# Two-layer decoder with a grouped self-attention stage: the next product's first four weight parts are converted while the current product ends, instead of between the chunks of the head projection

## The chip, the cores and the metric
The kernel runs on one core of a Trainium2 chip. The metric is the device time of one execution in microseconds (us); the number given for a kernel is the median over its runs. Five engines matter: TensorE (PE, with its weight loads shown as PEld), VectorE (DVE), ScalarE (ACT), GpSimd (POOL) and SyncE (SP), whose queue issues nearly all the transfers.

## The reference
Sixteen sequences of 112 tokens with 1024 features pass through two layers. Each sub-layer adds its result to its input and normalises the sum.

```python
x = _layernorm(x + _L0_attn_ref(x, ...))     # block-masked linear layer
x = _layernorm(x + _L0_xattn_ref(x, ctx...)) # cross attention, 375 context rows
x = _layernorm(x + _L0_ffn_ref(x, ...))      # routed slots, gate
x = _layernorm(x + _L1_attn_ref(x, weight_qkv, weight_proj))
x = _layernorm(x + _L1_xattn_ref(x, ctx...))
x = _layernorm(x + _L1_ffn_ref(x, ...))      # low-rank experts, top 16
```

The change touches only the fourth line. It is a causal self attention with 8 key/value heads of width 128 and 4 query heads on each. As the array has its sequences on the first axis and the reference reads that axis as the sequence, attention runs over the 16 entries of axis 0 for each of the 112 positions:

```python
qkv = einsum('sbh,ph->sbp', tokens, weight_qkv)   # 8 groups of 4 q, 1 k, 1 v
scores = where(causal, einsum('bhsd,bhtd->bhst', q, k) * scale, min)
out = einsum('bhst,bhtd->bhsd', softmax(scores), v)
return einsum('sbe,he->sbh', out, weight_proj)
```

## The kernel before
The program is three parts: a stage over tokens (layer 0), the self attention, and a second stage over tokens (the rest of layer 1). The self attention is written by hand, engine by engine, and every engine works through its own list in order; semaphores join the lists.

**Groups and products.** The 112 positions are worked in two halves of 7 chunks (NC = 7) of 128 rows. A "group" `G` is one key/value head for one half, so there are 16 (`GROUPS`), 8 (`NKV`) to a half. Each group has three "products": `KV` (the key and value rows of the weights), `Q01` and `Q23` (two query heads each). A product is done with a seven-multiplication block scheme, and its seven steps (`OPS`) are called `B11, T1, T2, B21, T3, T4, B22`, numbers 0 to 6. Step number `n` counts through all products. Each step is 12 matmuls: every operand is split into a rounded high part and a low part, and three of the four pairings are summed.

**Where a step's weights come from.** SyncE loads quarters of the weights to `raw` (6 places). ACT makes the high part (`cast_weight`, line 1731: `raw` or `mid` to `sa_r_hi`), and POOL subtracts it to make the low part (`low`, line 1444). The parts stand in a ring of 4 places (`RING`), so the cast for step `n` waits until step `n - 4` is done (`prod_ok`). Steps T1 and T2 use sums of quarters that POOL makes in `mid`: line 1456 (`mid = a21 + a22`, needs all four quarters loaded), and after the low part of T1 line 1460 (`mid = mid - a11`). The cast of T1 waits for the first and that of T2 for the second (`mix_ok`).

**The projection.** After `Q01` of most groups comes the head projection of the group before (`hp = 1`: `project(G - 1, 1)`), and after `Q23` that of its own (`project(G, 0)`); `late_project` and `ends_half` say where this differs (the last group of a half runs both projections at its end). There are 28 projections that follow a `Q01` or `Q23` product and are not at the end of a half. For each of 7 chunks PE multiplies the probabilities with the values (`weigh`, line 1614), ACT rounds the result (`weighted`, line 1789: `sa_o_hi`), DVE makes the low part (`low_weighted`, line 1947: `sa_o_lo`), and PE multiplies with the projection weights (line 1633, 12 matmuls). The first `weigh` stands in the middle of step `B22` of the product before. The second stands at the head of `project` and waits for `o_lo` of the first; nothing else stands between on PE.

**ACT's list before.** `follow(G, pr, o)` gives ACT's work beside step `o`: copies of a bank (`keep`, line 1768), and the cast for the step four later; in a product with a projection behind it the casts of steps 3 to 6 are replaced by the two casts of the projection's own weights (`cast_head`, line 1741, at `B21` and `T3`), and the first four casts of the next product are made in `weighted`, one after each of the first four `o_hi` casts.

Of the kernel before, what the change touches and what calls it, by code (L numbers as in the profile page):

```python
# [1129 lines left out]
def self_attention(nc, io, sem, stale):  # L1130
# [13 lines left out]
    OPS, RING = 7, 4  # L1144
    KV, Q01, Q23 = range(3)

    B11, T1, T2, B21, T3, T4, B22 = range(OPS)
# [3 lines left out]
    ends_half = lambda G: G % NKV == NKV - 1  # L1151
# [55 lines left out]
    with ExitStack() as ctx:  # L1207
# [12 lines left out]
        def mixed(G):  # L1220
            first = 0 if ends_half(G) else 1
            return banks[:, first:first + 4, 0:2 * 32].rearrange("p b (j t) -> p j b t", j=2)
# [32 lines left out]
        def ring_of(G):  # L1255
            hi, lo = regions[G // NKV]
            return tuple(x[:].rearrange("p (r k n) -> p r k n", r=RING, k=HALF_KT) for x in (hi, lo))

        def heads_of(G, hp):
            own = 1 - G // NKV  # L1260
            hi, lo = regions[1 - own if ends_half(G) and hp else own]
            return tuple(x[:].rearrange("p (j n) -> p j n", j=2) for x in (hi, lo))

        def weight_source(G, pr):
            first = place[G, units(pr)[0], None, 0]
            a11, a21, a22, a12 = (raw[:, (first + i) % 6, :] for i in range(4))
            return [x.rearrange("p (k n) -> p k n", k=HALF_KT) for x in (a11, mid[:], mid[:], a12, a11, a22, a12)]
# [414 lines left out]
        def _(act):  # L1682
            def norm(m, row, signal):
                act.wait_ge(rstd_ok, m + 1)
                nc.scalar.activation(row, row, ACT.Identity, bias=nbias[:, m:m + 1], scale=rstd[:, m:m + 1]).then_inc(signal, 1)
# [16 lines left out]
            def high_parts(half, c, i=0):  # L1702
                if half and (c or i):
                    act.wait_ge(part_stored, 2 * 16 * (made(1, c, i) - made(1, 0, 0)))
                n = 0
                for o in (MAKE if half == 0 else ROUNDS[i]):
                    if o in (T1, T2, T3, T4):
                        n += 1
                        act.wait_ge(diff_ok, 4 * (NC * half + c) + (3 * i if half else 0) + n)
                    nc.scalar.copy(operand_place(half, c, o)[0], operand_source(half, c, o)).then_inc(hi_ok, 1)  # L1710

            def loaded(i):
                act.wait_ge(ld_raw[i // 2 % 3], 32 * (i // 6 + 1))

            def cast_weight(n):
                m, o = n // OPS, n % OPS
                G, pr = m // 3, m % 3
                first = place[G, units(pr)[0], None, 0]
                if o == B11:
                    loaded(first)  # L1720
                if o == B21 or o == T1:
                    loaded(first + 2)
                if o in (T1, T2):
                    act.wait_ge(mix_ok, 4 * m + o)
                if o in (T3, B22):
                    act.wait_ge(mix_ok, 4 * m + 4)
                if n >= RING:
                    act.wait_ge(prod_ok, n - RING + 1)
                if G == NKV and pr == KV and o < RING:
                    act.wait_ge(proj_ok, heads_done(G - 1, 0))  # L1730
                nc.scalar.copy(ring_of(G)[0][:, n % RING, :, :], weight_source(G, pr)[o]).then_inc(cast_ok, 1)  # L1731

            def cast_head(G, hp, j):
                if j == 0 and ends_half(G) and hp:
                    act.wait_ge(prod_ok, OPS * 3 * (G + 1))
                elif j == 0 and nth[G, hp]:
                    G0, hp0 = projects[nth[G, hp] - 1]
                    act.wait_ge(proj_ok, heads_done(G0, hp0))
                i = place[G, None, 2 * hp + j, 0]
                loaded(i)  # L1740
                nc.scalar.copy(heads_of(G, hp)[0][:, j, :],
                               raw[:, i % 6:i % 6 + 2, :].rearrange("p x n -> p (x n)")).then_inc(cast_ok, 1)

            def follow(G, pr, o):
                n = OPS * (3 * G + pr) + o
                owner = (G - 1, 1) if pr == Q01 and late_project(G) else (G, 0) if pr == Q23 else None
                if o % 2 == 0 and o < B22:
                    keep(G, pr, o // 2)
                if owner is None or o < B21:
                    cast_weight(n + RING)  # L1750
                elif o in (B21, T3):
                    cast_head(*owner, o - B21)

            def keep(G, pr, which):
                m = 3 * G + pr
                width = NV if pr == KV else NV // LEN * LATER
                if which == 0:
                    if m:
                        act.wait_ge(comb_ok, 4 * m - 1)
                    else:  # L1760
                        act.wait_ge(lo_ok, OPS * NC)
                elif which == 1:
                    if m:
                        act.wait_ge(comb_ok, 4 * m)
                else:
                    act.wait_ge(comb_ok, 4 * m + 1)
                act.wait_ge(prod_ok, OPS * m + (B11, T2, T3)[which] + 1)
                nc.scalar.copy(kept[:, which % 2, 0:width], bank_a[:, 0:width]).then_inc(kept_ok, 1)  # L1768

            def take_exp(G, hp):  # L1770
                act.wait_ge(arg_ok, 2 * G + hp + 1)
                nc.scalar.activation(ex, sm, ACT.Exp).then_inc(exp_ok, 1)
# [7 lines left out]
                                   ring[:, b, 0:P * n].rearrange("p (c d) -> p c d", c=n)).then_inc(val_ok, 1)  # L1780
                    act.drain().then_inc(ring_free[b], 1)

            def weighted(G, hp, following=None):
                store = (STORE0, STORE1)[G // NKV]
                last = ends_half(G) and hp == 1
                for c in range(NC):
                    n = NC * nth[G, hp] + c
                    act.wait_ge(pv_ok, n + 1)
                    nc.scalar.copy(o_hi[:, :, n % 2, :].rearrange("p j (b t) -> p j b t", b=4), mixed(G)).then_inc(o_hi_ok, 1)  # L1789
                    if following is not None and c < RING:  # L1790
                        cast_weight(following + c)
                    if ends_half(G) and hp == 0 and c == 1:
                        take_exp(G, 1)
                    if hp == 0 and c == 2 and late_row(G) is not None:
                        high_parts(1, late_row(G), 1)
                    if ends_half(G) and hp == 0 and c in (3, 4):
                        cast_head(G, 1, c - 3)
                    if last and c == 1 and G + 1 < GROUPS:
                        for first in range(RING):
                            cast_weight(OPS * 3 * (G + 1) + first)  # L1800
                    if last and c >= 3:
                        norm(store + c - 3, acc[:, c - 3, :], y_ok)
                if last:
                    for c in range(NC - 3, NC):
                        norm(store + c, acc[:, c, :], y_ok)
# [26 lines left out]
            for G in range(GROUPS):  # L1832
                r = late_row(G)
                for o in range(OPS):
                    follow(G, KV, o)
                    if o == T1 and late_project(G):
                        take_exp(G - 1, 1)
                    if o == T4 and r is not None:
                        norm(EARLY1 + r, late[:], norm_ok)
                for o in range(OPS):  # L1840
                    follow(G, Q01, o)
                    if o == B11 and r is not None:
                        copy_turned(1, r)
                        high_parts(1, r, 0)
                if late_project(G):
                    weighted(G - 1, 1, OPS * (3 * G + Q23))
                for o in range(OPS):
                    follow(G, Q23, o)
                    if o == B11:
                        values(G)  # L1850
                    if o == T1:
                        take_exp(G, 0)
                weighted(G, 0, None if ends_half(G) else OPS * 3 * (G + 1))
                if ends_half(G):
                    weighted(G, 1)

# [277 lines left out]
```

## Time and profile before

| | |
|---|---|
| median of 3 runs | 3300.66 us (3293.89 to 3305.06) |
| the profiled execution | 3293.89 us |
| its span, first to last instruction | 3292.1 us |
| around the span | 1.8 us |
| PE busy | 3026.7 us (92%) |
| DVE, ACT, POOL busy | 2056.6, 1620.1, 1151.7 us |
| mean granted clock of TensorE | 0.967 of full speed |

The self attention runs from about 790 to 2590 us of the span. The page cuts the span in 40 equal slices; a digit is the busy share in tenths, and PEclk is the clock granted to TensorE, in tenths. A timeline row reads: start, duration, engine, line, operation, output and inputs, and in brackets how long the engine had been idle before it and what it was released by.

### The profile page before, as it was taken

The page shows a single profiled execution, that of the slowest core. Times are in us where ns is not written, and L with a number is a line of the kernel's source. Part 1 is how long each engine was busy: PE and PEld are TensorE (multiplying, and loading weights), DVE is VectorE, ACT ScalarE, POOL GpSimd, SP SyncE. Part 2 cuts the span into 40 slices and gives each one's busy share as a digit, 9 for nine tenths or more (in the row PEclk, how much of TensorE's full clock was granted, in tenths as well). Part 3 has the DMA queues.
Part 4 walks back from the last instruction along what each step waited for, and adds up shares of the span by engine and source line. Part 5 has one row for each costly group of instructions (what it writes and reads, how often), then busy time and mean ns, then how long its engine had stood idle before and what let it go on. Part 6 is the DMA issues. An engine that isn't in the chain of part 4 may idle for free. (4 is left out here: it accounts for less than half of the span.)

```text
span 3292.1 us, 69902 instructions
## 1 busy us (share of the span) xinstructions
PE 3026.7 (92%) x26232; PEld 2524.7 (77%) x26232; DVE 2056.6 (62%) x4937; ACT 1620.1 (49%) x4162; POOL 1151.7 (35%) x1023
## 2 busy tenths in 40 slices
PE   5999999995599999999978999999999699999997
PEld 4888888873487788788867887888887578888886
DVE  6788888884555455555543445444454588888886
ACT  3787787783532333233313222222222387787774
POOL 2222222212254545454516654645544101111110
PEclk8999999996699999999998999999999799999999
DMA  9777778752012222122235221212211765555551
GB/s 277 196 184 190 189 191 200 188 128 84 30 59 76 71 81 86 64 71 91 90 124 207 73 74 66 74 52 71 78 65 52 253 164 150 150 149 149 149 144 46
DMA packets 233103, 397.94 MB, mean 121 GB/s; under 512 B 31185, under 2 KB 160817, under 8 KB 232258
## 3 DMA queue, kind: packets, MB, share of 16 engines
q1 hardware_dynamic: 229312, 391.27, 42.1%
q8 instruction: 212, 3.47, 0.5%
q10 hardware_dynamic: 3458, 2.20, 0.2%
q14 instruction: 121, 0.99, 0.1%
HBM read 296.97 MB, written 96.42 MB: 119 GB/s over the span
## 5 line engine op out<-in xcount | busy, mean ns | idle before, releaser
L1444 POOL TENSOR_TENSOR sa_r_lo<-sa_raw,sa_r_hi 128x512 fp32r<-128x512 f32 (+1 forms) x304 | 462.9, 1523 | 694.4 <-ACT sa_r_hi L1731 619.0
L750 ACT ACTIVATE L_probs<-L_masked,L_least 112x375 f32<-112x375 f32 x1024 | 627.9, 615 | 80.0 <-DVE L_least L879 76.0
L879 DVE CUSTOM_DVE_ANT_0 L_masked<-L_scores,L_nmask 112x375 f32<-112x375 f32 x1024 | 552.4, 543 | 169.9 <-PE L_scores L483 132.7
L488 PEld LDWEIGHTS L_turned<-ident_sb,L_probs 112*125 112x125 f32 x3072 | 455.7, 189 | 105.7 <-issue 47.7
L488 PE MATMUL L_turned<-ident_sb,L_probs 112*125 112x112 f32 x3072 | 525.2, 280 | 5.6 <-ACT L_probsT L745 3.5
L1579 PE MATMUL sa_banks<-both_hi,sa_r_hi 128*128 128x420 f32 (+1 forms) x1344 | 490.9, 365 | 23.9 <-DVE both_lo L1901 11.8
L1579 PE MATMUL sa_banks<-both_hi,sa_r_lo 128*128 128x420 f32 (+1 forms) x1344 | 482.7, 359 | 0.0
L1579 PE MATMUL sa_banks<-both_lo,sa_r_hi 128*128 128x420 f32 (+1 forms) x1344 | 482.5, 359 | 0.0
L1962 DVE TENSOR_TENSOR sa_acc<-sa_acc,sa_banks 128x512 f32<-128x512 f32 x448 | 306.8, 686 | 272.1 <-PE sa_banks L1633 269.3
L483 PE MATMUL L_scores<-L_krep,L_qrep 128*112 128x376 f32 x1024 | 417.0, 408 | 7.2 <-DMA L_qrep<-query_parts 5.3
L745 ACT COPY L_probsT<-L_turned 125x336 f32<-125x336 f32 x768 | 336.4, 438 | 175.1 <-PE L_turned L488 166.7
L1633 PE MATMUL sa_banks<-sa_r_hi,sa_o_hi 128*128 128x512 f32 x896 | 375.8, 419 | 6.9 <-DVE sa_acc L1962 6.9
L1633 PE MATMUL sa_banks<-sa_r_hi,sa_o_lo 128*128 128x512 f32 x896 | 355.0, 396 | 0.0
L1633 PE MATMUL sa_banks<-sa_r_lo,sa_o_hi 128*128 128x512 f32 x896 | 353.9, 395 | 0.0
L1789 ACT CAST sa_o_hi<-sa_banks 128x256 fp32r<-128x256 f32 x224 | 83.2, 371 | 468.2 <-PE sa_banks L1614 468.0
L1579 PEld LDWEIGHTS sa_banks<-both_hi,sa_r_hi 128*128 128x128 f32 x1344 | 254.0, 189 | 46.2 <-issue 28.5
L385 POOL TENSOR_TENSOR L_attn<-L_attn,L_xcur 112x512 f32<-112x512 f32 x64 | 82.3, 1286 | 586.3 <-DVEq L892 586.3
L1768 ACT COPY sa_kept<-sa_banks 128x420 f32<-128x420 f32 (+1 forms) x144 | 74.4, 517 | 412.1 <-PE sa_banks L1579 409.3
L1579 PEld LDWEIGHTS sa_banks<-both_lo,sa_r_hi 128*128 128x128 f32 x1344 | 254.1, 189 | 11.0
L1579 PEld LDWEIGHTS sa_banks<-both_hi,sa_r_lo 128*128 128x128 f32 x1344 | 253.8, 189 | 10.0
L1917 DVE TENSOR_TENSOR sa_qT<-sa_banks,sa_kept 128x420 f32<-128x420 f32 x128 | 115.2, 901 | 212.4 <-PE sa_banks L1579 160.4
L1731 ACT CAST sa_r_hi<-sa_raw 128x512 fp32r<-128x512 f32 x240 | 148.2, 621 | 175.9 <-PE sa_banks L1579 94.0
(318 smaller groups left out, 5494.1 us busy)
## 6 DMA issues: line engine op xcount, KB each, us to landing
L_qrep<-query_parts SPq DMA_DIRECT2D x256, 224.0 KB, 6.1
sa_raw<-in_wqkvU_dram SPq DMA_DIRECT2D x192, 256.0 KB, 3.2
L_krep<-ctx_parts SPq DMA_DIRECT2D x256, 188.0 KB, 4.2
sa_raw<-in_wprojU_dram SPq DMA_DIRECT2D x128, 256.0 KB, 3.0
query_parts<-L_qT_hi SPq DMA_DIRECT2D x64, 224.0 KB, 8.5
query_parts<-L_qT_lo SPq DMA_DIRECT2D x64, 224.0 KB, 9.4
L_xcur<-x SPq DMA_DIRECT2D x32, 448.0 KB, 5.1
L_val<-in_ctx_dram SPq DMA_DIRECT2D x64, 187.5 KB
```

The source lines that it names most:

```text
L483: pe.matmul(scores[0:S, (NH * t + n) % 3, 0:TP], qrep[:, gq, r, gi, :], krep[:, 4 * gq + gi, :], start=True, stop=True).then_inc(score_ok, 1)
L488: mm = pe.transpose(turned[0:TC, m % 2, S * j:S * j + S], probs[0:S, m % 4, TC * j:TC * j + TC], ident[0:S, 0:S])
L745: nc.scalar.copy(probsT[:, m % 8, :, :], turned[0:TC, m % 2, 0:TJ * S].rearrange("p (j s) -> p j s", s=S)).then_inc(copied_s, 1)
L750: nc.scalar.activation(probs[0:S, e % 4, :], masked[0:S, e % 4, :], ACT.Exp, bias=least[0:S, e:e + 1], scale=-1.0, accum_out=rsum[0:S, e:e ...
L879: v.tensor_tensor_reduce(out=masked[0:S, n % 4, :], in0=scores[0:S, (NH * t + n) % 3, 0:T], in1=nmask[0:S, :], scale=1.0, scalar=HUGE, op0 ...
L1444: p.tensor_tensor(lo, src, hi.bitcast(F32), ALU.subtract).then_inc(done, 1)
L1579: mm = pe.matmul(out_of[o][:, 0:width], a[:, n % RING, k, :], right, start=(o in opens and i == 0), stop=(i == 3 * HALF_KT - 1), skip_grou ...
L1633: mm = pe.matmul(out, a[:, j, n % 2, :], b[:, j, 512 * h:512 * h + 512], start=(i == 0), stop=(i == 5))
L1731: nc.scalar.copy(ring_of(G)[0][:, n % RING, :, :], weight_source(G, pr)[o]).then_inc(cast_ok, 1)
L1789: nc.scalar.copy(o_hi[:, :, n % 2, :].rearrange("p j (b t) -> p j b t", b=4), mixed(G)).then_inc(o_hi_ok, 1)
L1917: v.tensor_tensor(dst, src, held, ALU.add).then_inc(comb_ok, 1)
L1962: v.tensor_tensor(acc[:, c, cols], acc[:, c, cols], ring[:, b, :], ALU.add).then_inc(ring_free[b], 1)
```

## The change
`weighted` loses its casts. `follow` gets them: in a product with a projection behind it (and not the last product of a half), at step T4 it makes the cast for step `n + 2`, which is the next product's B11, and at B22 those for `n + 2`, `n + 3` and `n + 4`, which are T1, T2 and B21. So all four now stand in ACT's list ahead of the first `o_hi` cast of the projection.

```diff
             def follow(G, pr, o):
                 n = OPS * (3 * G + pr) + o
+                last = pr == Q23 and ends_half(G)
                 owner = (G - 1, 1) if pr == Q01 and late_project(G) else (G, 0) if pr == Q23 else None
...
                 elif o in (B21, T3):
                     cast_head(*owner, o - B21)
+                elif not last:
+                    cast_weight(n + 2)
+                if owner and o == B22 and not last:
+                    cast_weight(n + 3)
+                    cast_weight(n + 4)
...
-            def weighted(G, hp, following=None):
+            def weighted(G, hp):
...
-                    if following is not None and c < RING:
-                        cast_weight(following + c)
...
-                    weighted(G - 1, 1, OPS * (3 * G + Q23))
+                    weighted(G - 1, 1)
...
-                weighted(G, 0, None if ends_half(G) else OPS * 3 * (G + 1))
+                weighted(G, 0)
```

The lists of PE, DVE, POOL and SP stay as they are. Line numbers after `follow` grow: `keep` 1768 becomes 1774, `weighted` 1789 becomes 1795.

ACT's list around the projection after `Q01` of group 1, before; a row is line, operation, output and input, and the semaphores it waits for. `sa_pv_ok` is the sign of `weigh`, `sa_prod_ok` that of a step, `sa_mix_ok` that of POOL's sums:

```order
L1741 CAST sa_r_hi<-sa_raw 128x1024 [waits sa_ld_raw1]
L1789 CAST sa_o_hi<-sa_banks 128x2x128 [waits sa_pv_ok]
L1731 CAST sa_r_hi<-sa_raw 128x512 [waits sa_prod_ok,sa_ld_raw2]
L1789 CAST sa_o_hi<-sa_banks 128x2x128 [waits sa_pv_ok]
L1731 CAST sa_r_hi<-sa_mid 128x512 [waits sa_prod_ok,sa_mix_ok,sa_ld_raw0]
L1789 CAST sa_o_hi<-sa_banks 128x2x128 [waits sa_pv_ok]
L1731 CAST sa_r_hi<-sa_mid 128x512 [waits sa_prod_ok,sa_mix_ok]
L1789 CAST sa_o_hi<-sa_banks 128x2x128 [waits sa_pv_ok]
L1731 CAST sa_r_hi<-sa_raw 128x512 [waits sa_prod_ok,sa_ld_raw0]
L1789 CAST sa_o_hi<-sa_banks 128x2x128 [waits sa_pv_ok] x3
```

The same place now:

```order
L1741 CAST sa_r_hi<-sa_raw 128x1024 [waits sa_ld_raw1]
L1731 CAST sa_r_hi<-sa_raw 128x512 [waits sa_prod_ok,sa_ld_raw2]
L1731 CAST sa_r_hi<-sa_mid 128x512 [waits sa_prod_ok,sa_mix_ok,sa_ld_raw0]
L1731 CAST sa_r_hi<-sa_mid 128x512 [waits sa_prod_ok,sa_mix_ok]
L1731 CAST sa_r_hi<-sa_raw 128x512 [waits sa_prod_ok,sa_ld_raw0]
L1795 CAST sa_o_hi<-sa_banks 128x2x128 [waits sa_pv_ok] x7
```

The four casts of line 1731 (B11, T1, T2, B21 of the next product) have moved ahead of all seven `o_hi` casts.

ACT's list around the projection after `Q23` of group 1, before; the line 1710 casts belong to a row of the second half that is prepared on the side:

```order
L1741 CAST sa_r_hi<-sa_raw 128x1024 [waits sa_ld_raw2]
L1789 CAST sa_o_hi<-sa_banks 128x2x128 [waits sa_pv_ok]
L1731 CAST sa_r_hi<-sa_raw 128x512 [waits sa_prod_ok,sa_ld_raw0]
L1789 CAST sa_o_hi<-sa_banks 128x2x128 [waits sa_pv_ok]
L1731 CAST sa_r_hi<-sa_mid 128x512 [waits sa_prod_ok,sa_mix_ok,sa_ld_raw1]
L1789 CAST sa_o_hi<-sa_banks 128x2x128 [waits sa_pv_ok]
L1731 CAST sa_r_hi<-sa_mid 128x512 [waits sa_prod_ok,sa_mix_ok]
L1710 CAST both_hi<-sa_late 128x256 [waits sa_part_stored]
```

And now:

```order
L1741 CAST sa_r_hi<-sa_raw 128x1024 [waits sa_ld_raw2]
L1731 CAST sa_r_hi<-sa_raw 128x512 [waits sa_prod_ok,sa_ld_raw0]
L1731 CAST sa_r_hi<-sa_mid 128x512 [waits sa_prod_ok,sa_mix_ok,sa_ld_raw1]
L1731 CAST sa_r_hi<-sa_mid 128x512 [waits sa_prod_ok,sa_mix_ok]
L1731 CAST sa_r_hi<-sa_raw 128x512 [waits sa_prod_ok,sa_ld_raw1]
L1795 CAST sa_o_hi<-sa_banks 128x2x128 [waits sa_pv_ok] x3
L1710 CAST both_hi<-sa_late 128x256 [waits sa_part_stored]
```

Here too the cast of T2, with its wait for the second sum of POOL, now stands ahead of the first `o_hi` cast.

## Rows read from the trace of the kernel before

**Rows 1.** The page, busy time, share of the span and instructions of each engine.

```profile
PE 3026.7 (92%) x26232; PEld 2524.7 (77%) x26232; DVE 2056.6 (62%) x4937; ACT 1620.1 (49%) x4162; POOL 1151.7 (35%) x1023
```

**Rows 2.** Waits of PE in the whole span: total us, times, longest.

```profile
PE sa_banks L1614 <- DVE sa_o_lo L1947: 61.3, 33, 20.4
...
PE sa_banks L1579 <- POOL sa_r_lo L1444: 4.0, 1, 4.0
```

**Rows 3.** Timeline, PE, end of B22 and start of a projection (after Q23).

```profile
1251.83 0.45 PE L1614 MATMUL sa_banks<-sa_probsT,sa_val 32*128 32x64 f32 x8
...
1253.28 0.35 PE L1579 MATMUL sa_banks<-both_hi,sa_r_lo 128*128 128x420 f32 x1
1254.93 0.45 PE L1614 MATMUL sa_banks<-sa_probsT,sa_val 32*128 32x64 f32 x8 [1.30 <-DVE sa_o_lo L1947]
```

**Rows 4.** Timeline, ACT and DVE, same place.

```profile
1252.33 0.37 ACT L1789 CAST sa_o_hi<-sa_banks 128x256 fp32r<-128x256 f32 x1 [2.35 <-PE sa_banks L1614]
...
1253.67 0.87 DVE L1917 TENSOR_TENSOR sa_qT<-sa_banks,sa_kept 128x420 f32<-128x420 f32 x1 [1.99 <-PE sa_banks L1579]
1254.38 0.40 DVE L1947 TENSOR_TENSOR sa_o_lo<-sa_banks,sa_o_hi 128x256 fp32r<-128x256 f32 x1
```

**Rows 5.** Timeline, POOL, same place.

```profile
1238.41 1.28 POOL L1444 TENSOR_TENSOR sa_r_lo<-sa_raw,sa_r_hi 128x512 fp32r<-128x512 f32 x1 [13.78 <-ACT sa_r_hi L1731]
...
1252.93 1.27 POOL L1456 TENSOR_TENSOR sa_mid<-sa_raw 128x512 f32<-128x512 f32 x1 [0.43 <-DMA sa_raw<-in_wqkvU_dram]
```

**Rows 6.** Timeline, PE and POOL, a projection whose sum starts late for its loads.

```profile
1317.60 0.45 PE L1614 MATMUL sa_banks<-sa_probsT,sa_val 32*128 32x64 f32 x8 [1.29 <-DVE sa_o_lo L1947]
...
1319.75 1.30 POOL L1456 TENSOR_TENSOR sa_mid<-sa_raw 128x512 f32<-128x512 f32 x1 [3.48 <-DMA sa_raw<-in_wqkvU_dram]
...
1323.70 1.28 POOL L1460 TENSOR_TENSOR sa_mid<-sa_mid,sa_raw 128x512 f32<-128x512 f32 x1 [0.16 <-issue]
```

**Rows 7.** Timeline, ACT, same projection: cast of T2, an o_hi cast, cast of B21.

```profile
1325.01 0.62 ACT L1731 CAST sa_r_hi<-sa_mid 128x512 fp32r<-128x512 f32 x1 [3.00 <-POOL sa_mid L1460]
1325.53 0.37 ACT L1789 CAST sa_o_hi<-sa_banks 128x256 fp32r<-128x256 f32 x1
1325.80 0.62 ACT L1731 CAST sa_r_hi<-sa_raw 128x512 fp32r<-128x512 f32 x1
```

**Rows 8.** Timeline, POOL and PE, a projection of the second half, after Q23.

```profile
1918.90 2.37 POOL L1483 TENSOR_TENSOR both_lo<-sa_raw,both_hi 128x1024 fp32r<-128x1024 f32 x1
...
1919.89 0.45 PE L1614 MATMUL sa_banks<-sa_probsT,sa_val 32*128 32x64 f32 x8 [1.30 <-DVE sa_o_lo L1947]
...
1921.51 1.29 POOL L1456 TENSOR_TENSOR sa_mid<-sa_raw 128x512 f32<-128x512 f32 x1 [0.24 <-issue]
```

**Rows 9.** Timeline, PE and POOL, the extremes among the seven like rows 6.

```profile
1529.63 0.45 PE L1614 MATMUL sa_banks<-sa_probsT,sa_val 32*128 32x64 f32 x8 [1.30 <-DVE sa_o_lo L1947]
...
1530.94 1.30 POOL L1456 TENSOR_TENSOR sa_mid<-sa_raw 128x512 f32<-128x512 f32 x1 [2.41 <-DMA sa_raw<-in_wqkvU_dram]
...
1635.44 0.45 PE L1614 MATMUL sa_banks<-sa_probsT,sa_val 32*128 32x64 f32 x8 [1.29 <-DVE sa_o_lo L1947]
...
1638.33 1.28 POOL L1456 TENSOR_TENSOR sa_mid<-sa_raw 128x512 f32<-128x512 f32 x1 [4.26 <-DMA sa_raw<-in_wqkvU_dram]
```

**Rows 10.** Timeline, PE, the first matmul after three longer waits.

```profile
1083.75 0.72 PE L1579 MATMUL sa_banks<-both_hi,sa_r_hi 128*128 128x420 f32 x1 [4.05 <-POOL sa_r_lo L1444]
...
1738.17 0.70 PE L1614 MATMUL sa_banks<-sa_probsT,sa_val 32*128 32x64 f32 x8 [20.36 <-DVE sa_o_lo L1947]
...
1793.08 0.69 PE L1579 MATMUL sa_banks<-both_hi,sa_r_hi 128*128 128x420 f32 x1 [4.84 <-DVE sa_qT L1917]
```

**Rows 11.** Windows: length, PE, PEld, DVE, ACT, POOL busy, granted clock, DMA.

```profile
1082.00:1084.00 2.00, 0.25 (x1) 0.25 (x2) 0.00 (x0) 0.62 (x1) 2.00 (x3) 0.92 0.00 0
1084.00:1086.00 2.00, 2.00 (x6) 1.91 (x7) 0.00 (x0) 0.00 (x0) 1.84 (x2) 0.50 0.00 0
1086.00:1088.00 2.00, 1.83 (x7) 1.40 (x5) 0.00 (x0) 1.61 (x2) 1.84 (x3) 0.72 0.00 0
...
994.00:996.00 2.00, 2.00 (x10) 1.64 (x9) 1.11 (x2) 0.49 (x2) 0.95 (x1) 1.00 0.82 299
```

**Rows 12.** Timeline, PE, the second and third chunk after the 20.36 us wait.

```profile
1743.45 0.45 PE L1614 MATMUL sa_banks<-sa_probsT,sa_val 32*128 32x64 f32 x8
...
1746.81 0.34 PE L1614 MATMUL sa_banks<-sa_probsT,sa_val 32*128 32x64 f32 x4
```

## The prediction

> **What bounds the kernel now.** I read the busy shares first: TensorE is busy for 92% of the span, the others for 62% or less [rows 1]. The change touches ACT's list alone, so it can bring only what PE waits for ACT's products, and it can cost whatever PE is made to wait. The table of waits comes next. PE waited 4.0 us in the whole span for weight parts that POOL makes from ACT's casts, and 61.3 us in 33 waits for `sa_o_lo`, the low part of the attention output [rows 2]. So earlier weights are worth little, and the `o_hi` and `o_lo` chain is the one that PE feels.
>
> Then the timeline at the start of a projection. The first `weigh` starts at 1251.83 in the middle of B22, B22's last matmul is shown from 1253.28 to 1253.63, and the second `weigh` starts at 1254.93, after 1.30 us of idle time [rows 3]. Beside that, ACT casts `o_hi` at once, at 1252.33; DVE first adds the query rows of B22 (1253.67, 0.87 us), then makes `o_lo` (1254.38, 0.40 us), whose end at 1254.78 frees PE 0.15 us later [rows 4]. So DVE ends this wait, and ACT has some 1.7 us in hand. The pattern repeats at all 28 projections that the change touches, with a wait of 1.29 to 1.31 us each.
>
> **The change part by part.** It adds no work. The casts of the next product's B11, T1, T2 and B21 (0.62 us each) leave the gaps between the `o_hi` casts and stand ahead of the first one. ACT runs its list in order, so the first `o_hi` waits for the slowest thing that any of the four waits for. For B21 that is the end of B22 (its place in the ring). For T2 it is POOL's second sum, line 1460, which stands behind four operations: the first sum (line 1456, which needs all four quarters loaded), the low part of B11, the low part of T1, the second sum itself. I price this chain, as nothing on POOL or in the loads moves it earlier: the quarters' places come free by the projection's own weights, whose casts stay where they are.
>
> Length of the chain. Where no cast held POOL up, the first sum starts at 1319.75 and the second ends at 1323.70 + 1.28 = 1324.98: 5.23 us [rows 6]. ACT starts the cast of T2 at 1325.01, 0.03 us later, and what follows it 0.52 us after [rows 7]. With the cast of B21 in between, `o_hi` starts 0.03 + 0.52 + 0.52 = 1.07 us after the sum and takes 0.37 us [rows 7]; then `o_lo` 0.03 us later, taking 0.42 us (0.40 in rows 4, 0.42 in most chunks), and PE 0.15 us after that. Together 1.07 + 0.37 + 0.03 + 0.42 + 0.15 = 2.04 us. So the second `weigh` starts 5.23 + 2.04 = 7.27 us after the first sum starts. DVE's sum of query rows is long done by then.
>
> Three kinds of projections, by when the first sum starts:
> - 14 (after Q23 in the first half, after Q01 in the second): first sum at 1252.93, released by a load [rows 5]. PE would resume at 1260.20 in place of 1254.93 [rows 3]: 5.27 us more. 14 x 5.27 = 73.8 us.
> - 7 (after Q01, first half): first sum at 1319.75, after loads that came late, in place of PE at 1317.60 [rows 6]. PE at 1327.02: 9.42 us more, 65.9 us in all. The extremes of the seven start the sum 1.31 us (1530.94 against 1529.63) and 2.89 us (1638.33 against 1635.44) after PE's old start, where this one has 2.15 [rows 9]; that bounds the 65.9 by 60 and 71.
> - 7 (after Q23, second half): POOL splits the experts' weights first, so the first sum starts at 1921.51 against PE at 1919.89 [rows 8]: 1.62 + 7.27 = 8.89 us more, 62.2 us in all.
>
> The sum of the waits is 73.8 + 65.9 + 62.2 = 201.9 us. Nothing covers it: PE's list has nothing between the end of B22 and the second `weigh`. Queued behind the held `o_hi` on ACT are only the other six of the projection and the next product's copies, which PE reaches later still. What is given back is at most the 4.0 us of rows 2, and I count it as nothing.
>
> TensorE's clock comes on top. After waits of 4.05, 20.36 and 4.84 us [rows 10] the granted clock was at the lower level: 0.50 in the two us after the first one's end, 0.72 in the next [rows 11], that is 1.2 GHz at first and then partly 2.4. The loss from 1083.75 on is 0.25 x 0.50 + 2 x 0.50 + 2 x 0.28 = 1.7 us. After the 20.36 us wait the first chunk took 1743.45 - 1738.17 = 5.28 us [rows 10, 12] and the second 3.36 us [rows 12]: 1.9 us lost. After the 1.3 us waits the clock stays at 1.00 [rows 11]. The new waits are 1.3 + 5.3 = 6.6 to 1.3 + 9.4 = 10.7 us, all above 4.05, so I take 1.8 us for each: 28 x 1.8 = 50.4 us. The ends for this term are nothing (should a 6.6 us wait here not lower it) and 28 x 2.5 = 70 us.
>
> The Trainium skill, "TensorE: Matmul & The Clock Gate", section "Terms", prices time at the lower clock as that time multiplied by one minus the granted share. With the some 3.5 us for which rows 11 show it lowered this would give 1.7 us a wait, 48 us in all; the trace agrees within its scatter.
>
> The base is the profiled execution, 3293.89 us (span 3292.1 and 1.8 around it). 3293.9 + 201.9 + 50.4 = 3546.2, so I predict 3547 us. The median shown is 6.8 us above this execution, so a median after may lie as much higher; the range holds that.
>
> **The rivals.**
> - *Only the casts themselves are paid (about 3300 us).* If POOL's second sum were ready when B22 ends, `o_hi` would wait only for the ring place of B21: B22's end is seen by DVE at 1253.67 [rows 4], plus 0.52, 0.37, 0.03 with `o_lo` 0.42 and 0.15 gives 1255.16 against 1254.93, or 0.23 us a projection and 6.4 us in all. For it: the cast of B11 now comes a product step or two earlier, so POOL gets work sooner. Against it: the first sum of POOL starts at 1252.93 only when a load has landed [rows 5], and that load is not moved.
> - *Faster: POOL's idle time is used (3290 down to 3257 us).* POOL was idle 13.78 us before the first low part of a later step [rows 5], and an ACT list free of casts serves every chunk at once. It would bring the 4.0 us of rows 2, and at the very most the 28 x 1.3 = 36.4 us in front of the projections too. Against it: those 1.3 us are ended by DVE [rows 4], which needs B22 itself. It decides only if the sum of T2 is ready before the middle of B22. The Trainium skill, "Perfetto Trace Analysis", section "Optimization Strategy", advises to make what the busiest engine waits for start sooner. Read that way the moved casts should help, yet rows 2 price the weights that start sooner at 4.0 us and put the waits on the chain that is delayed; the sum by it would be 3290, by the rows 3547.
> - *The waits come and the clock stays (3496 us).* 3293.9 + 201.9. Against it: both waits between 4 and 5 us lowered the clock [rows 10, 11].
> - *Less of the wait (about 3400 us).* If with slack in front the loads come earlier against PE than now, first sums would start some 3.5 us earlier at all 28, taking off about 100 us, and some waits fall below those that lower the clock. The loads are issued as places come free beside PE's steps, so they should move with PE. The late kind might gain: its lateness is a queue of stores ahead of the loads.
> - *Longer (3590 us and up).* The clock stays low for two chunks longer after each wait, some 1.5 us more each, or the loads meet the accumulated traffic.
>
> **How the numbers follow.** The forecast 0.80 (3515 to 3580), clock stays 0.03, less of the wait 0.06, longer 0.04, only the casts 0.04, faster 0.03. A difference under 0.3% (10 us) can't be told from no change here; the "only the casts" case, at 0.2%, counts as half no change and half slower. Faster is 0.02 for the upper part of the faster case; same is 0.02 + 0.01 = 0.03; slower is 0.95. The range for 8 times in 10 is 3505 to 3585: the waits by their bounds (190 to 215) and the clock by 25 to 70.
>
> **What would show it.** The wait of PE line 1614 on `sa_o_lo` should rise from 61.3 to about 263 us in the same some 33 times. In the timeline ACT should cast T2 straight after line 1460 with the first `o_hi` two casts behind, and PE idle for 6.6, 10.7 and 10.2 us by kind. PEclk in the middle slices should fall from 9 to 8 or 9 mixed, and the mean of line 1633's matmuls rise by 28 x 1.8 us over their number. POOL's long idle times before line 1444 should shrink without any gain to PE. Wrong it would be if the first sum starts well before B22's end, or if the second `weigh` starts before the second sum is done.

## The result: 3563.28 us against 3302.86 us, 7.9% slower

The changed kernel took 3563.28 us (median of 4 runs, 3561.53 to 3569.17) where the kernel before, on the same chip, took 3302.86 us. The ratio is 1.0792 with a 95% interval of 1.0760 to 1.0824, that is 260 us more. The prediction was 3547 us, with 3505 to 3585 as its range.

The page of the changed kernel, busy shares and the granted clock by slice (to be held against [rows 1]):

```profile
PE 3101.2 (87%) x26232; PEld 2573.5 (72%) x26232; DVE 2059.1 (58%) x4937; ACT 1621.5 (45%) x4162; POOL 1145.7 (32%) x1023
...
PEclk9999999975989999989898899989899989999999
```

The counts of instructions are the same, and DVE, ACT and POOL are as busy as before to within 6 us. Only PE grew, by 75 us of busy time (its weight loads, PEld, by 49), and the span by 272 us (3564.2 against 3292.1). The missing part is idle time. The waits of PE in the whole span, as in [rows 2]:

```profile
PE sa_banks L1614 <- DVE sa_o_lo L1951: 261.8, 33, 20.5
...
PE sa_banks L1579 <- POOL sa_r_lo L1444: 4.0, 1, 4.0
```

The same 33 waits for `sa_o_lo` now total 261.8 us in place of 61.3, and the one wait for weight parts that earlier weights might have saved is there unchanged, 4.0 us. So nothing came back and 200 us went. The timeline at the projection of [rows 3 to 5] (PE, then ACT and POOL, then DVE):

```profile
1310.62 0.35 PE L1579 MATMUL sa_banks<-both_hi,sa_r_lo 128*128 128x420 f32 x1
...
1317.51 0.70 PE L1614 MATMUL sa_banks<-sa_probsT,sa_val 32*128 32x64 f32 x8 [6.54 <-DVE sa_o_lo L1951]
...
1311.67 0.62 ACT L1731 CAST sa_r_hi<-sa_mid 128x512 fp32r<-128x512 f32 x1 [3.86 <-issue]
1315.49 0.62 ACT L1731 CAST sa_r_hi<-sa_mid 128x512 fp32r<-128x512 f32 x1 [3.21 <-POOL sa_mid L1460]
1316.02 0.61 ACT L1731 CAST sa_r_hi<-sa_raw 128x512 fp32r<-128x512 f32 x1
1316.54 0.36 ACT L1795 CAST sa_o_hi<-sa_banks 128x256 fp32r<-128x256 f32 x1
...
1310.32 1.27 POOL L1456 TENSOR_TENSOR sa_mid<-sa_raw 128x512 f32<-128x512 f32 x1 [0.51 <-DMA sa_raw<-in_wqkvU_dram]
...
1314.20 1.26 POOL L1460 TENSOR_TENSOR sa_mid<-sa_mid,sa_raw 128x512 f32<-128x512 f32 x1 [0.16 <-issue]
...
1316.93 0.42 DVE L1951 TENSOR_TENSOR sa_o_lo<-sa_banks,sa_o_hi 128x256 fp32r<-128x256 f32 x1 [5.06 <-ACT sa_o_hi L1795]
```

Read it backwards from PE. PE starts at 1317.51 on `o_lo` (1316.93 + 0.42), which waited for `o_hi` (1316.54), which stood behind the cast of B21 and the cast of T2. The latter was released by POOL's second sum, done at 1314.20 + 1.26 = 1315.46. That chain began at 1310.32, when a load landed, as before. Note the bracket on PE's row: it names `sa_o_lo` and DVE, as it did before. The holder has changed, and only the rows behind it tell so.

The clock shows in windows over the same place (length, PE, PEld, DVE, ACT, POOL busy, granted clock, DMA):

```profile
1312.00:1314.00 2.00, 0.00 (x0) 0.00 (x0) 0.00 (x0) 0.29 (x1) 2.00 (x2) 1.00 0.00 0
1314.00:1316.00 2.00, 0.00 (x0) 0.00 (x0) 0.00 (x0) 0.51 (x1) 1.67 (x3) 0.81 0.00 0
1316.00:1318.00 2.00, 0.49 (x8) 0.52 (x8) 0.42 (x1) 0.90 (x3) 2.00 (x2) 0.50 0.00 0
1318.00:1320.00 2.00, 2.00 (x8) 1.51 (x8) 0.42 (x1) 0.37 (x1) 1.84 (x3) 0.50 0.00 0
1320.00:1322.00 2.00, 2.00 (x6) 1.60 (x5) 0.69 (x1) 0.00 (x0) 0.79 (x1) 0.50 0.00 0
1322.00:1324.00 2.00, 2.00 (x15) 1.35 (x15) 0.84 (x2) 0.56 (x2) 0.00 (x0) 0.98 0.00 0
```

And in the timeline, at the start of the next chunk:

```profile
1322.92 0.45 PE L1614 MATMUL sa_banks<-sa_probsT,sa_val 32*128 32x64 f32 x8
```

The clock falls from 1.00 to 0.50 (2.4 to 1.2 GHz) while PE is idle, and stays there for some 4.5 us of work. The first chunk takes 1322.92 - 1317.51 = 5.41 us, where an undisturbed one takes 3.36.

I measured both terms at all 28 projections of each trace: the idle time between B22's last matmul and the second `weigh`, and by how much the first chunk exceeds 3.36 us.

| | before | changed |
|---|---|---|
| idle, 14 projections (mean) | 1.31 | 6.55 |
| idle, 7 after Q01 in the first half | 1.30 | 10.66 |
| idle, 7 after Q23 in the second half | 1.31 | 10.09 |
| idle, sum of 28 | 36.5 | 236.9 |
| first chunk's excess, sum of 28 | 0.1 | 66.1 |

The excess does not follow the length of the wait: in the mean it is 2.3 us at the 14 projections with 6.55 us of idle time and 2.4 us at the 14 with 10 us or more. The low clock hardly outlasted the first chunk, as the second chunks are too long by only 0.6 us in all.

The idle time grew by 200.4 us and the first chunks by 66.0 us. Together that is 266.4 of the 272.1 us by which the two spans differ. The other 5.7 us lie scattered, and I did not assign them.

### The profile page after: what moved, and what is told of

It reads as the page before. It is cut to its first block and busy times, and to the rows that moved or that the text cites. A ratio compares the mean times of both kernels' runs of the same rounds, so it can differ in the third digit from the quotient of the medians.

```text
span 3564.2 us, 69902 instructions
## 1 busy us (share of the span) xinstructions
PE 3101.2 (87%) x26232; PEld 2573.5 (72%) x26232; DVE 2059.1 (58%) x4937; ACT 1621.5 (45%) x4162; POOL 1145.7 (32%) x1023
## 5 line engine op out<-in xcount | busy, mean ns | idle before, releaser
L1444 POOL TENSOR_TENSOR sa_r_lo<-sa_raw,sa_r_hi 128x512 fp32r<-128x512 f32 (+1 forms) x304 | 462.5, 1521 | 987.5 <-ACT sa_r_hi L1731 908.6
L1633 PE MATMUL sa_banks<-sa_r_hi,sa_o_hi 128*128 128x512 f32 x896 | 402.0, 449 | 6.9 <-DVE sa_acc L1966 6.9
L1633 PE MATMUL sa_banks<-sa_r_lo,sa_o_hi 128*128 128x512 f32 x896 | 377.6, 421 | 0.0
L1633 PE MATMUL sa_banks<-sa_r_hi,sa_o_lo 128*128 128x512 f32 x896 | 377.0, 421 | 0.0
L1614 PE MATMUL sa_banks<-sa_probsT,sa_val 32*128 32x64 f32 x1792 | 108.9, 314 | 264.2 <-DVE sa_o_lo L1951 261.8
L1614 PEld LDWEIGHTS sa_banks<-sa_probsT,sa_val 32*128 32x128 f32 x1792 | 77.7, 200 | 345.4 <-issue 324.4
```

The lines of the kernel that those rows point to most:

```text
L1444: p.tensor_tensor(lo, src, hi.bitcast(F32), ALU.subtract).then_inc(done, 1)
L1614: mm = pe.matmul(banks[:, (0 if ends_half(G) else 1) + q, 0:2 * 32], val[at, c, :], probsT[at, hp, :, c, :], start=True, stop=True)
L1633: mm = pe.matmul(out, a[:, j, n % 2, :], b[:, j, 512 * h:512 * h + 512], start=(i == 0), stop=(i == 5))
```

## The experiments

**One, two or three casts early.** In the changed kernel all four casts stand ahead of the first `o_hi`. Here only the first `AHEAD` of them do; the others stay in `weighted`, one behind each `o_hi` cast. The bound of the casts in `follow` follows from `AHEAD`.

```diff
+            AHEAD = 1                       # 2, 3
...
-                elif not last:
+                elif not last and o - T4 < AHEAD:
                     cast_weight(n + 2)
                 if owner and o == B22 and not last:
-                    cast_weight(n + 3)
-                    cast_weight(n + 4)
+                    for i in range(2, AHEAD):
+                        cast_weight(n + 1 + i)
...
+                    if following is not None and c < RING - AHEAD:
+                        cast_weight(following + AHEAD + c)
```

One early:

> As the changed kernel, but only the first of the next product's four casts (B11) is made early, at step T4; T1, T2 and B21 stay between the chunks of the projection, after the o_hi casts of chunks 0 to 2. Theory (the first o_hi waits for the slowest thing that a cast ahead of it waits for): only the seven projections whose loads come late (after Q01, first half) wait longer, since there the first quarter lands some 2 us after B22 ends: 2.0+0.5+0.4+0.6 = 3.5 us of PE idle in place of 1.3, 7 x 2.2 = 15 us, and at most 10 us of lower clock: 3318 to 3328 us. Rival (a cost in proportion to the casts moved, a quarter of the measured 260 us): 3368 us. Rival (each cast costs only its own 0.5 us): 3303 us.

Measured: 3345.4 us (before on that chip 3310.59), ratio 1.0107 (1.0079 to 1.0135), 35 us more. All three expectations missed, the theory's own by the least. It was right on the first wait: the seven late projections waited 3.73 us in the mean (3.5 expected), and all others 1.3 us. Two things were left out of it. The later casts also moved up by one chunk, so that T1's cast, with its wait for POOL's first sum, now stood before chunk 1's `o_hi`. PE in a projection of the second half, then ACT and POOL:

```profile
1850.16 0.45 PE L1614 MATMUL sa_banks<-sa_probsT,sa_val 32*128 32x64 f32 x8 [1.30 <-DVE sa_o_lo L1955]
...
1854.54 0.45 PE L1614 MATMUL sa_banks<-sa_probsT,sa_val 32*128 32x64 f32 x8 [0.94 <-DVE sa_o_lo L1955]
...
1853.14 0.62 ACT L1731 CAST sa_r_hi<-sa_mid 128x512 fp32r<-128x512 f32 x1 [4.41 <-issue]
1853.66 0.36 ACT L1797 CAST sa_o_hi<-sa_banks 128x256 fp32r<-128x256 f32 x1
...
1851.78 1.29 POOL L1456 TENSOR_TENSOR sa_mid<-sa_raw 128x512 f32<-128x512 f32 x1 [0.24 <-issue]
```

The cast of T1 starts 0.07 us after POOL's first sum ends (1851.78 + 1.29 = 1853.07), and the `o_hi` cast stands right behind it: the 0.94 us is that cast's doing. Six projections have such a wait, and one of 0.45 us a chunk later, so that PE's waits for `sa_o_lo` total 87.3 us in 45 waits (61.3 in 33 before). And the clock fell even after first waits of 1.3 us, at 5 of the 21 projections that kept them. One of them in the timeline:

```profile
2222.84 0.55 PE L1614 MATMUL sa_banks<-sa_probsT,sa_val 32*128 32x64 f32 x8 [1.32 <-DVE sa_o_lo L1955]
```

And the windows behind it, the granted clock third from the end:

```profile
2222.00:2224.00 2.00, 1.16 (x10) 0.97 (x11) 0.86 (x3) 0.96 (x2) 2.00 (x2) 0.77 0.57 214
2224.00:2226.00 2.00, 2.00 (x6) 1.57 (x5) 0.26 (x1) 0.16 (x1) 1.67 (x3) 0.50 0.00 0
```

That these falls come from the change is not shown. The one trace of the kernel before has none, but it is of that kernel's fastest execution, with a mean granted clock of 0.967. Its seven executions on this chip had 0.957 to 0.964, and no trace tells where they lost it.

Two early:

> As the changed kernel, with B11 and T1 early and T2 and B21 left between the chunks. Theory: the first o_hi now waits for POOL's first sum, not for the second, and the second weigh starts 2.8 us after that sum begins: at 14 projections 2.1 us after B22's end (0.8 more than before, 11 us), at 14 others 6.2 and 5.7 us (4.9 and 4.4 more, 65 us), which also lowers the clock at those 14 (2.35 us each, 33 us): 3412 us. Rival in proportion to the casts moved (half of 260): 3433 us. Rival of the casts' own time: 3318 us. The two first lie near each other in time; the traces part them, as the theory has 14 short and 14 long waits and a lowered clock only after the long ones.

Measured: 3435.94 us, ratio 1.0370 (1.0346 to 1.0395), 122 us more than before. By the time alone the rival in proportion is nearer (130 us more against the theory's 109). The trace parts them. The waits fall in two sorts as the theory said, 2.04 us at 14 projections (2.1 expected), and 6.60 and 5.77 us at seven each (6.2 and 5.7); in proportion they would all be near half of the changed kernel's. What the theory missed is the clock after the short waits. With 2.0 us idle the first chunk took 4.89 us in the mean, so it fell there too, some 21 us in all. POOL's first sum, ACT and PE at one of them:

```profile
1403.32 1.28 POOL L1456 TENSOR_TENSOR sa_mid<-sa_raw 128x512 f32<-128x512 f32 x1 [0.25 <-DMA sa_raw<-in_wqkvU_dram]
...
1404.67 0.62 ACT L1731 CAST sa_r_hi<-sa_mid 128x512 fp32r<-128x512 f32 x1 [3.61 <-issue]
1405.20 0.37 ACT L1797 CAST sa_o_hi<-sa_banks 128x256 fp32r<-128x256 f32 x1
...
1406.17 0.47 PE L1614 MATMUL sa_banks<-sa_probsT,sa_val 32*128 32x64 f32 x5 [1.99 <-DVE sa_o_lo L1955]
```

Three early:

> As the changed kernel, with B11, T1 and T2 early and only B21 left between the chunks. Theory: the wait for POOL's second sum is there in full; only the cast of B21 (0.52 us) is gone from in front of the first o_hi: 28 x 0.52 = 15 us less than the changed kernel, 3549 us. Rival in proportion to the casts moved (three quarters of 260): 3498 us. Rival (the wait is for B22's end, through the ring place of B21, not for the sum): about 3300 us.

Measured: 3548.64 us, ratio 1.0712 (1.0688 to 1.0736). That the time meets the theory's 3549 us to 0.4 is luck, as the kernel before took 7.7 us more on this chip than on the one that the 3549 was worked out from. By the two ratios it is 26 us less than the changed kernel, give or take 13, where 15 was said. The trace is the better test. The sum of the 28 waits is 221.9 us against 236.9 for the changed kernel, 15.0 us less for one cast of 0.52 us at 28 places. Both rivals are out. Adding T2 to the early ones costs 107 us of waits (115.2 to 221.9) at one blow, and adding B21 costs 15. ACT there, the cast of T2 released by the second sum and `o_hi` directly behind it:

```profile
1312.04 0.62 ACT L1731 CAST sa_r_hi<-sa_mid 128x512 fp32r<-128x512 f32 x1 [3.21 <-POOL sa_mid L1460]
1312.57 0.36 ACT L1797 CAST sa_o_hi<-sa_banks 128x256 fp32r<-128x256 f32 x1
```

**PE kept busy in the wait.** The changed kernel, with matmuls between B22 and the second `weigh` whose result nobody uses (operands written short here).

```diff
+                if not ends_half(G):
+                    late_sum = (hp == 1) == (G < NKV)
+                    spare = bank("proj", G, hp, 0, 0)
+                    for _ in range(44 if late_sum else 25):
+                        pe.matmul(spare[:, 0:420], x_hi[B11, 128 columns], x_hi[T1, 420 columns], start=True, stop=True)
                 pe.wait_ge(p_ok, 2 * (nth[G, hp] + 1))
```

> The changed kernel, and on PE, between B22 and the second weigh of the 28 projections, matmuls whose result is not used (25 of 420 columns, about 4.9 us, where the wait is 6.5 us; 44, about 8.6 us, where it is 10.1 to 10.5), into the bank that the projection overwrites next. They fill most of the wait. Theory (the first chunk after each wait takes 5.7 us in place of 3.36 because of the granted clock): the waits end at the same times, the clock stays up, and 28 x 2.35 = 66 us come back: 3497 us, with the first chunk at 3.4 us. Rival (the first chunk is slow because ACT, POOL and DVE work beside it): no gain, 3563 us or above.

Measured: 3516.2 us, ratio 1.0616 (1.0587 to 1.0644), 58 us less than the changed kernel by the two ratios. Adding work made it faster. The time from B22 to the second `weigh` stayed (238.1 us in all against 236.9), and the first chunks' excess fell from 66.1 to 11.7 us. PE at a late projection:

```profile
1251.61 8.67 PE L1624 MATMUL sa_banks<-both_hi 128*128 128x420 f32 x44
1262.26 0.45 PE L1614 MATMUL sa_banks<-sa_probsT,sa_val 32*128 32x64 f32 x8 [1.98 <-DVE sa_o_lo L1958]
...
1265.63 0.45 PE L1614 MATMUL sa_banks<-sa_probsT,sa_val 32*128 32x64 f32 x8
```

The first chunk is back at 3.37 us. So the second term is the clock's and not one of other engines' work beside it. It did not come back in full, since at 8 of the 28 the clock fell in the idle time that was left, 1.6 to 3.4 us. At the other 20, with 0.9 to 2.2 us left, it did not.

**The first `o_hi` ahead of the three casts.** The changed kernel, with ACT's `o_hi` cast of chunk 0 taken out of `weighted` and put at step B22, ahead of the casts of T1, T2 and B21.

```diff
                 elif not last:
+                    if o == B22:
+                        first_high(*owner)        # wait pv_ok, cast o_hi of chunk 0
                     cast_weight(n + 2)
```

> The changed kernel with one thing undone: at step B22 the o_hi cast of chunk 0 stands ahead of the casts of T1, T2 and B21, which still stand ahead of chunk 1's. Theory (the wait follows whichever o_hi stands behind the second sum): the projection starts as before, 1.3 us after B22, and PE then waits at its third weigh, 4.7 us after B22, for chunk 1's o_lo, which is ready 6.5 us (14 projections) or 10.1 to 10.7 us (14) after B22: 14 x 1.9 + 7 x 6.0 + 7 x 5.5 = 107 us, and a lowered clock at the latter 14 (33 us): 3443 us. Rival (only chunk 0 is sensitive, as PE has a buffer of one chunk): 3303 us.

Measured: 3431.52 us, ratio 1.0392 (1.0375 to 1.0409), 129 us more than before. The rival fell, and the theory held in kind: the wait moved one chunk on. At a projection of the second half PE starts after 1.30 us as before, and then stands still in front of its third `weigh`. PE, then ACT:

```profile
1889.00 0.34 PE L1614 MATMUL sa_banks<-sa_probsT,sa_val 32*128 32x64 f32 x4 [1.30 <-DVE sa_o_lo L1959]
...
1897.85 0.70 PE L1614 MATMUL sa_banks<-sa_probsT,sa_val 32*128 32x64 f32 x8 [5.41 <-DVE sa_o_lo L1959]
...
1895.93 0.62 ACT L1731 CAST sa_r_hi<-sa_mid 128x512 fp32r<-128x512 f32 x1 [3.21 <-POOL sa_mid L1460]
1896.45 0.61 ACT L1731 CAST sa_r_hi<-sa_raw 128x512 fp32r<-128x512 f32 x1
1896.97 0.37 ACT L1803 CAST sa_o_hi<-sa_banks 128x256 fp32r<-128x256 f32 x1
```

The waits of the whole span:

```profile
PE sa_banks L1614 <- DVE sa_o_lo L1959: 147.0, 59, 20.9
```

That is 86 us more than before where the theory had 107, and the lowered clock cost more than its 33 us, as chunks behind the short waits were slowed too. The time came near to the expected 3443 us in part because the two misses offset each other. This order alone gives half of the loss back. One detail missed: at the seven late projections B11's cast, at T4, still stood ahead of the first `o_hi` and waited for its load, so PE's first wait there was 3.72 us.

**DVE's order, in the kernel before.** This tests my reading of the 1.3 us waits, and is the one version that could beat both.

```diff
                 for n in range(4):
+                    if n == 3 and not ends_half(G):
+                        low_weighted(G, 0, 0)
                     combine(G, Q23, n)
...
             def accumulate(G, hp):
-                if not (ends_half(G) and hp):
+                if ends_half(G) and not hp:
                     low_weighted(G, hp, 0)
```

The same is done for `Q01` with `late_project(G)` and `low_weighted(G - 1, 1, 0)`.

> The kernel before with one thing moved on DVE: the first o_lo of the 28 projections is made ahead of the sum of B22's query rows, not behind it. My reading of before (DVE, held by that sum, ends the 1.3 us waits at the start of each projection, while o_hi has long been ready): the waits go, 28 x 1.3 = 36 us, 3266 us, faster than both kernels. Rival (PE would wait there anyway, for the transfer of a sign between engines or for the projection's weights): 3303 us.

Measured: 3261.66 us against 3302.27, ratio 0.9875 (0.9854 to 0.9895), 41 us less. PE's waits for `sa_o_lo` fell from 61.3 us in 33 to 26.0 in 6, of which one at the end of a half is 20.9 us. DVE and PE at a projection, then the waits:

```profile
1246.25 0.42 DVE L1947 TENSOR_TENSOR sa_o_lo<-sa_banks,sa_o_hi 128x256 fp32r<-128x256 f32 x1 [1.06 <-ACT sa_o_hi L1789]
1247.18 0.90 DVE L1917 TENSOR_TENSOR sa_qT<-sa_banks,sa_kept 128x420 f32<-128x420 f32 x1 [0.50 <-PE sa_banks L1579]
...
1247.07 0.45 PE L1614 MATMUL sa_banks<-sa_probsT,sa_val 32*128 32x64 f32 x8
...
PE sa_banks L1614 <- DVE sa_o_lo L1947: 26.0, 6, 20.9
```

`o_lo` is done at 1246.67, before B22 ends, and the second `weigh` follows without a gap. This kernel is faster than both.

**The same move of DVE's, in the changed kernel.**

> The changed kernel with the DVE move of the kernel 'low_first' on top (the first o_lo ahead of the sum of B22's query rows). In the kernel before, that sum ended the wait at the start of a projection; in the changed one the o_hi cast does, some 4 to 9 us later than the sum. Theory: nothing is gained by it now, the waits stay at 6.5, 10.7 and 10.1 us: 3563 us, ratio to before 1.079; and as the sum itself now stands behind the late o_lo, up to 0.9 us a projection could be lost if anything of the next product waits for it, 25 us at most. Rival (the gain of low_first adds to the loss of the change): 3523 us, ratio 1.067.

Measured: 3569.54 us, ratio 1.0769 (1.0730 to 1.0807), not told apart from the changed kernel's 1.0792. The waits are 6.41, 10.62 and 10.07 us in the mean, and PE's waits for `sa_o_lo` 259.5 us. What was worth 41 us in one kernel brings nothing that can be told in the other, where the 28 waits are 2.3 us shorter in all: there DVE's sum no longer holds up the wait's end.

## Why the prediction was right, and where it missed, point by point

- *What bounds it.* PE's table of waits named the chain and priced the other side at 4.0 us [rows 2]. That wait is still 4.0 us in the changed kernel.
- *Who has slack at the start of a projection.* That DVE's sum, not ACT, ended the 1.3 us was read from [rows 4]. Moving it took those waits away in the kernel before and did nothing in the changed one.
- *The length of the chain.* Predicted 5.23 + 2.04 = 7.27 us from the first sum to the second `weigh`. At the place shown it was 1317.51 - 1310.32 = 7.19 us, and 7.17 to 7.24 at all 28. Its second part, from the second sum's end to the second `weigh`, was 2.04 or 2.05 us at 27 of them (2.11 at one). The step from two to three early casts shows that the second sum carries it, and the fourth cast adds its 0.52 us.
- *The three kinds.* Predicted waits of 6.6, 10.7 and 10.2 us; measured 6.55, 10.66 and 10.09. Their sum grew by 200.4 us where 201.9 was said. That the first sum would start at the same distance from PE also held: 0.65 us ahead of B22's end at the place shown, 0.70 before [rows 3, 5]. With that the rival by which waits in front would let the loads catch up is out.
- *The clock: right in kind, the term too small.* The step "so I take 1.8 us for each: 28 x 1.8 = 50.4 us" missed; the loss was 2.36 us for each, 66 us in all. Two waits of [rows 10], with losses of 1.7 and 1.9 us, gave the 1.8, and they lie in the lower half of what follows such a wait: in the changed kernel's 28 the first chunk's excess ran from 1.4 to 2.7 us. What I had too small was how long the low clock lasts behind the wait: at the place shown PE worked 0.49 + 2 + 2 = 4.5 us at 0.50 and the chunk was 2.05 us too long, where [rows 11] have 0.25 + 2 us and a part of the next window. The Trainium skill, "TensorE: Matmul & The Clock Gate", section "Terms", multiplies the time at the lower clock by one minus the granted share. By that factor the 4.5 us cost an estimated 2.2 us, and the trace agrees within 0.2 us.
- *The whole.* 252.3 us was said, against 272.1 between the two profiled executions: the clock's 15.6 too little, 5.7 that no term holds, the waits' 1.5 too much. Between the medians it is 260, since the profiled execution before was the fastest of its kernel, 9 us under the median; this makes the miss look smaller than it is. The range held because it was wide enough for the clock term, whose upper end was 70 us.
- *The rivals.* "Only the casts themselves" and "faster" needed the second sum ready by B22's end; in the changed kernel it was ready 4.3 us or more behind it at every projection. "The clock stays" is out by the windows and by the kernel that kept PE busy. "Longer" is out by the second chunks, which ran at full speed. (The low end of "faster", 3257 us, leaves out the 4.0 us of [rows 2]; both gains together would give 3253.5.)
- *A sign that did not come.* POOL's idle time before line 1444 was to shrink and grew: before the casts from `raw` it was 694.4 us and became 987.5 us. The casts of four steps are early, but the ring has no more than four places. So the fifth low part still waits for the first step of the next product, behind a projection that now takes longer: at the places of [rows 5] and of the projection after it, POOL's idle time in front of it went from 13.8 and 17.8 us to 24.7 and 27.6. PE does not wait for it, as its 4.0 us in [rows 2] did not change.

## What to carry to other kernels

An engine's list is in order, so the price of moving an instruction forward is the latest of all its waits, paid by whatever it now stands in front of. Before moving preparation work "as early as possible", write down what ends each of its waits and when, and look whether the next instruction in that list is one that the busiest engine waits for. Where the busiest engine pauses, read the chain behind the name in the bracket: the same `sa_o_lo` was a matter of DVE's order in one kernel and of POOL's sum in the other.

## What the runs showed of the hardware that I had not expected

- TensorE's clock can fall after quite short pauses. With 2.0 us of idle time the first chunk was slowed at all 14 places (4.89 us in the mean against 3.36). With 1.3 us it was slowed at 5 of 21 places in one kernel and at none of 28 in the one trace of the kernel before, and behind the unused matmuls pauses of 0.9 to 2.2 us left it up at 20 places. So the length of the pause alone does not decide it, and what does is not shown; each fall after 1.3 us cost about 1.5 us, more than the pause itself.
- Matmuls of no use in a pause of 6.5 to 10.5 us made the kernel 58 us faster, with the pauses' ends unmoved.
